# Where the skip term and the gating product of a state-space layer are computed, and how often the decay sums are formed

### Which function is being tuned?

```python
proj = x @ W_in.T                      # z (512), xBC (640), dt (4)
xc = silu(conv(xBC))                   # depthwise, 4 taps
x_ssm, B_ssm, C_ssm = split(xc)        # 4 heads of 128; 64; 64
dt = softplus(dt_raw + dt_bias)
A = -exp(A_log)
y = _ssd(x_ssm, dt, A, B_ssm, C_ssm) + x_ssm * D[:, None]   # D: one number a head
y = y * rsqrt(mean(y * y) + EPS)
out = y * silu(z) @ W_out.T
```

### What was edited?

The skip term D*x is written by ScalarE into g, one head of the sequence at a time, before y is there; the diagonal matmuls and their constant go. VectorE adds bY to g. ScalarE squares the sum out of g, and GpSimd multiplies g by sz. The running sums of dt*A and the totals are formed for all four tiles of a sequence at once, with three matmuls in place of twelve, one copy out of PSUM and one exponential.

```diff
 # TensorE, front
-                tr(bSM[:, P:2 * P], xc[:, par, 4, tile], ident[:])
-                dcol = dA[:, par, j * H:(j + 1) * H]
-                last = mm(bSM[:, 2 * P:2 * P + H], tri[:], dcol, start=True, stop=True)
-                for hl in range(2):
-                    last = mm(bSM[hl * N:(hl + 1) * N, 2 * P + H:2 * P + H + 2], ones[:, 0:N],
-                              dcol.rearrange("p (a b) -> p a b", b=2)[:, :, hl], start=True, stop=True)
+                last = tr(bSM[:, P:2 * P], xc[:, par, 4, tile], ident[:])
+                if j == 0:
+
+                    first_, tot, end = 2 * P, 2 * P + TILES * H, 2 * P + CUM
+                    mm(bSM[:, first_:tot], tri[:], dA[:, par], start=True, stop=True)
+                    for hl in range(2):
+                        last = mm(bSM[hl * N:(hl + 1) * N, tot:end], ones[:, 0:N],
+                                  dA[:, par].rearrange("p (n b) -> p n b", b=2)[:, :, hl], start=True, stop=True)
                 last.then_inc(small_ready, 1)
 # TensorE, back
                 if j > 0:
-                    pe.wait_ge(g_ready, at(s, TILES, j - 1))
+                    pe.wait_ge(ysum_ready, at(s, TILES, j - 1))
...
                 for h in range(H):
                     a, hl = divmod(h, 2)
-                    mm(bY[:, h * P:(h + 1) * P], dskip_diag[:, h], xc[:, par, h, tile], start=True, stop=False)
-                    last = mm(bY[:, h * P:(h + 1) * P], xd[:, b, h], Wt[:, b, h], start=False, stop=(j == 0))
+                    last = mm(bY[:, h * P:(h + 1) * P], xd[:, b, h], Wt[:, b, h], start=True, stop=(j == 0))
 # ScalarE; the exponential of sm[:, b, P:P + 6] at the end of seg_exp goes, with its waits
+            def cumulative_exp(s, par):
+
+                act.wait_ge(cb_ready, at(s, TILES, 0))
+                if some(s) or s >= 2:
+                    act.wait_ge(s_ready, at(s - 2, 3, 2))
+                    act.wait_ge(cs_ready, at(s - 2, 3, 2))
+                fn(ec[:, par], cum[:], ACT.Exp).then_inc(ec_ready, 1)
+
+            def skip(s, par, h):
+
+                act.wait_ge(xc_ready, at(s, 5, h + 1))
+                if h == 0 and (some(s) or s >= 2):
+                    act.wait_ge(projC_ready, 1 + at(s - 2, len(C_SLOTS), C_SLOTS.index("out1")))
+                fn(g[:, par, h], xc[:, par, h], ACT.Copy, scale=dsk[:, h:h + 1]).then_inc(skip_ready, 1)
...
-            def square(s, j):
-                act.wait_ge(y_ready, at(s, TILES, j))
+            def square(s, par, j):
+                act.wait_ge(ysum_ready, at(s, TILES, j))
...
-                fn(sq[:, j % 2].rearrange("p h q -> p (h q)"), bY[:], ACT.Square).then_inc(sq_ready, 1)
+                fn(sq[:, j % 2], g[:, par, :, j * P:(j + 1) * P], ACT.Square).then_inc(sq_ready, 1)
 # ScalarE, order of one iteration
                     scale_x(it, par, 0)
                     seg_exp(it, 0)
+                    cumulative_exp(it, par)
+                    skip(it, par, H - 1)
...
+                    skip(a, 1 - par, 0)
                     z_tanh(a, 0)
                 if hasB:
-                    square(it, 3)
+                    square(it, par, 3)
                 if hasA:
                     conv_tanh(a, 4)
+                    skip(a, 1 - par, 1)
                     z_tanh(a, 1)
                     z_tanh(a, 2)
+                    skip(a, 1 - par, 2)
                     z_tanh(a, 3)
 # GpSimd; gate stands behind sum_squares of each tile
+            def gate(s, par, j):
+
+                if j == 0:
+                    pool.wait_ge(sz_ready, at(s, 4, 3))
+                tile = g[:, par, :, j * P:(j + 1) * P]
+                tt(tile, tile, sz[:, par, :, j * P:(j + 1) * P], ALU.mult).then_inc(g_ready, 1)
 # VectorE
             def tile_out(s, par, j):
                 dve.wait_ge(y_ready, at(s, TILES, j))
-                dve.wait_ge(sq_ready, at(s, TILES, j))
-                if j == 0 and (some(s) or s >= 2):
-                    dve.wait_ge(projC_ready, 1 + at(s - 2, len(C_SLOTS), len(C_SLOTS) - 1))
-                tt(g[:, par, :, j * P:(j + 1) * P], bY[:].rearrange("p (h q) -> p h q", h=H),
-                   sz[:, par, :, j * P:(j + 1) * P], ALU.mult).then_inc(g_ready, 1)
+                if j == 0:
+                    dve.wait_ge(skip_ready, at(s, H, H - 1))
+                tile = g[:, par, :, j * P:(j + 1) * P]
+                tt(tile, bY[:].rearrange("p (h q) -> p h q", h=H), tile, ALU.add).then_inc(ysum_ready, 1)
```

More of the change, by code:

```diff
@@ L45 @@
 ROUNDS = CAP // 8
+CUM = TILES * (H + H // 2)
 SLOTS = [("ssq", "C"), ("sel", "D"), ("out0", "C"), ("out1", "C"), ("m8", "A"), ("dt", "A"),
@@ L105, in build @@
         dsk = sb("dsk", [P, H])
-        dskip_diag = sb("dskip_diag", [P, H, P])
         bias_b = sb("bias_b", [P, E])
@@ L140, in build @@
         cbm = sb("cbm", [P, 2, P])
-        sm = sb("sm", [P, 2, P + 6])
-        ec = sb("ec", [P, 2, 6])
+        sm = sb("sm", [P, 2, P])
+        cum = sb("cum", [P, CUM])
+        ec = sb("ec", [P, 2, CUM])
         Wt = sb("Wt", [P, 2, H, P])
@@ L269, in build @@
         ds_ready, s_ready = S_("ds_ready"), S_("s_ready")
-        y_ready, skip_made = S_("y_ready"), S_("skip_made")
+        y_ready, skip_ready, ysum_ready = S_("y_ready"), S_("skip_ready"), S_("ysum_ready")
         g_ready, sq_ready, sqh_step, ss_ready = S_("g_ready"), S_("sq_ready"), S_("sqh_step"), S_("ss_ready")
@@ L512, in back @@
                 if j > 0:
-                    pe.wait_ge(g_ready, at(s, TILES, j - 1))
+                    pe.wait_ge(ysum_ready, at(s, TILES, j - 1))
                 elif not isinstance(s, int) or s > 0:
-                    pe.wait_ge(g_ready, at(s - 1, TILES, TILES - 1))
-                tile = slice(j * P, (j + 1) * P)
+                    pe.wait_ge(ysum_ready, at(s - 1, TILES, TILES - 1))
                 pe.wait_ge(w_ready, at(s, TILES, j))
@@ L556, in project @@
                         pe.wait_ge(consts_ready, 2)
-                        pe.wait_ge(skip_made, 1)
                 if name == "dt":
@@ L898, in iteration @@
                     act.wait_ge(consts_ready, 2)
+                    act.wait_ge(abc_ready, 2)
                 if hasB:
-                    square(it, 0)
+                    square(it, par, 0)
                     scale_x(it, par, 1)
@@ L914, in iteration @@
                 if hasB:
-                    square(it, 1)
+                    square(it, par, 1)
                 if hasC:
@@ L932, in iteration @@
                 if hasB:
-                    square(it, 2)
+                    square(it, par, 2)
                     scale_x(it, par, 3)
@@ L1016, in later_constants @@
                 nc.gpsimd.memset(gsx[:], -BIG).then_inc(consts_ready, 1)
-                pool.wait_ge(abc_ready, 2)
-                tt(dskip_diag[:], ident[:].rearrange("p (o q) -> p o q", o=1).to_broadcast([P, H, P]),
-                   dsk[:].rearrange("p (h o) -> p h o", o=1).to_broadcast([P, H, P]), ALU.mult).then_inc(skip_made, 1)
             def decay_in(s, par, j):
@@ L1080, in iteration @@
                     sum_squares(it, par, 0)
+                    gate(it, par, 0)
                 if hasC:
@@ L1089, in iteration @@
                     sum_squares(it, par, 1)
+                    gate(it, par, 1)
                     decay_in(it, par, 3)
@@ L1096, in iteration @@
                     sum_squares(it, par, 2)
+                    gate(it, par, 2)
                     weigh(it, 3)
@@ L1101, in iteration @@
                     sum_squares(it, par, 3)
+                    gate(it, par, 3)
                 if hasA:
@@ L1238, in read_small, with decays @@
                     dve.wait_ge(w_ready, at(s, TILES, j - 2))
-                    dve.wait_ge(ec_ready, at(s, TILES, j - 2))
                 elif some(s) or s > 0:
                     dve.wait_ge(w_ready, at(s - 1, TILES, j + 2))
-                    dve.wait_ge(ec_ready, at(s - 1, TILES, j + 2))
                 stt(cbm[:, b], bSM[:, 0:P], 0.25, tri[:], ALU.mult, ALU.mult)
-                cp(sm[:, b], bSM[:, P:2 * P + 6]).then_inc(cb_ready, 1)
-            def decays(s, j):
+                if j == 0:
+                    if some(s) or s > 0:
+                        dve.wait_ge(ec_ready, at(s - 1, 1))
+                    cp(cum[:], bSM[:, 2 * P:2 * P + CUM])
+                cp(sm[:, b], bSM[:, P:2 * P]).then_inc(cb_ready, 1)
+            def decays(s, par, j):
                 b = j % 2
                 dve.wait_ge(ex_ready, at(s, TILES, j))
-                dve.wait_ge(ec_ready, at(s, TILES, j))
+                dve.wait_ge(cb_ready, at(s, TILES, j))
+                if j == 1:
+                    dve.wait_ge(ec_ready, at(s, 1))
                 if j < TILES - 1:
@@ L1254, in decays, with state @@
                     stt(cs[:, b], sm[:, b, N:2 * N].rearrange("p (o n) -> p o n", o=1).to_broadcast([P, H, N]),
-                        0.25, ec[:, b, 0:H].rearrange("p (h o) -> p h o", o=1).to_broadcast([P, H, N]),
```

(20 more changed lines are left out.)

### Where does the old version spend its time?

How to read it: one execution, slowest core, us unless ns; L and a number is a source line. 1 busy time by engine, 2 the same in 40 slices (tenths; PEclk the granted TensorE clock), 3 DMA queues, 4 the chain that set the end, 5 groups by cost and what they waited for, 6 DMA issues and landing times.

```text
span 807.0 us, 12056 instructions
## 1 busy us (share of the span) xinstructions
PE 656.0 (81%) x3221; PEld 432.3 (54%) x3221; DVE 531.0 (66%) x1641; ACT 290.9 (36%) x706; POOL 283.0 (35%) x307
## 2 busy tenths in 40 slices
PE   3658898899989899988989999978551888787893
PEld 2236475556647556645755765756431545454551
DVE  2546568976888896897888688866876433343330
ACT  3344443444444444553444444232010322222220
POOL 3233333423242323332324243231101445554442
PEclk9789898999999899998989999978875866667555
DMA  8001001011102102102010200200202566677642
GB/s 289 6 2 58 1 1 32 2 40 47 34 1 86 32 0 85 32 0 85 0 33 0 85 6 0 85 1 1 85 0 79 153 158 168 143 176 175 162 108 27
DMA packets 38505, 50.06 MB, mean 62 GB/s; under 512 B 4192, under 2 KB 33600, under 8 KB 38336
## 3 DMA queue, kind: packets, MB, share of 16 engines
q1 hardware_dynamic: 32320, 40.17, 16.3%
q0 software_dynamic: 6144, 9.44, 6.7%
HBM read 34.63 MB, written 13.93 MB: 60 GB/s over the span
## 4 chain that ended last, share of the span: by engine, by line
DVE 33%; PE 27%; DMA 18%; issue 14%; ACT 4%; POOL 1%; DVEq 1%; POOLq 1%; ACTq 0%; SPq 0%
DMA out_y<-g,sidxi 18%; PE bR L566 9%; DVE acc L1221 6%; PE bR L581 4%; PE bY L522 2%; DVE acc L1224 2%; PE bY L523 2%; DVE first L1429 2%; DVE sc L1322 2%; PE bSEG L476 1%; DVE dtv L1200 1%; DVE keys L1432 1%; DVE kfirst L1449 1%; PE bY L525 1%; DVE xr L1170 1%
## 5 line engine op out<-in xcount | busy, mean ns | idle before, releaser
L566 PE MATMUL bR<-xnT,win 128*128 128x512 f32 x288 | 155.6, 678 | 29.2 <-DVE acc L1224 27.5
L566 PEld LDWEIGHTS bR<-xnT,win 128*128 128x128 f32 x288 | 57.1, 213 | 90.1 <-issue 50.3
L1051 POOL TENSOR_TENSOR xc<-cth,acc 128x512 f32<-128x512 f32 x40 | 51.0, 1275 | 144.1 <-ACT cth L802 143.4
L1221 DVE SCALAR_TENSOR_TENSOR acc<-bR,cw,acc 128x511 f32<-128x511 f32 x80 | 59.8, 747 | 23.3 <-ACT acc L795 20.3
L1130 POOL DMA_INDIRECT out_y<-g,sidxi x32 | 50.9, 1591 | 67.5 <-DMA out_y<-g,sidxi 50.1
L1058 POOL TENSOR_TENSOR sq<-sq 128x256 f32<-128x256 f32 x32 | 23.3, 728 | 125.2 <-ACT sq L869 125.2
L581 PE MATMUL bR<-wout,g 128*128 128x256 f32 x256 | 63.0, 409 | 2.6 <-DVE ms L1289 2.6
L581 PEld LDWEIGHTS bR<-wout,g 128*128 128x128 f32 x256 | 52.2, 207 | 11.6 <-DVE ms L1289 3.4
L522 PE MATMUL bY<-xc,dskip_diag 128*128 128x128 f32 x256 | 54.3, 295 | 0.9 <-ACT csT L845 0.9
L735 PE MATMUL bY<-wdr,sz 96*128 96x256 f32 x128 | 54.4, 567 | 0.5 <-ACT sz L968 0.5
L523 PE MATMUL bY<-Wt,xd 128*128 128x128 f32 x256 | 51.3, 283 | 0.0
(11 more groups left out here) (193 smaller groups left out, 1412.8 us busy)
## 6 DMA issues: line engine op xcount, KB each, us to landing
wgu<-in_w_gate SPq DMA_DIRECT2D x32, 192.0 KB, 2.6
wgu<-in_w_up SPq DMA_DIRECT2D x32, 192.0 KB, 2.9
wdr<-in_w_down SPq DMA_DIRECT2D x32, 192.0 KB, 4.1
rows<-xr SPq DMA_DIRECT2D x8, 640.0 KB, 3.3
xin<-in_x SPq DMA_DIRECT2D x8, 512.0 KB, 3.7
xres<-in_x SPq DMA_DIRECT2D x8, 512.0 KB, 5.9
out_y<-yo SPq DMA_DIRECT2D x8, 512.0 KB, 4.8
win<-in_w_in SPq DMA_DIRECT2D x1, 1156.0 KB, 5.8
```

The source lines that it names most:

```text
L566: last = mm(dst[:], win[:, k, m * P:(m + 1) * P], xnT[:, k, :], start=(k == 0), stop=(k == KD - 1))
L1051: tt(xc[:, par, c], cth[:, n % 2], acc[:, n % 2], ALU.mult).then_inc(xc_ready, 1)
L1221: stt(a[:, k:L], src[:, 0:L - k], cw[:, c, 3 - k:4 - k], a[:, k:L], ALU.mult, ALU.add).then_inc(conv_step, 1)
```

### What were the times without the change?

| what | value |
|---|---|
| median of 3 runs | 803.64 us |
| profiled execution, span | 807.0 us |
| TensorE matmuls busy | 656.0 us (81%) |
| VectorE busy | 531.0 us (66%) |
| ScalarE busy | 290.9 us (36%) |
| GpSimd busy | 283.0 us (35%) |
| square of y, ScalarE, line 869 | 32 of 593 ns |
| g from bY and sz, VectorE, line 1280 | 32 of 690 ns |
| exponential of bSEG, ScalarE, line 825, from 120 to 500 us | 23 in 14.5 us |
| weighing, GpSimd, line 1042 | 32 of 1,320 ns |
| idle VectorE before line 1280, waiting for the square, from 120 to 500 us | 6.1 us |
| idle VectorE before lines 1251 and 1254, waiting for the exponential of line 835, same window | 4.1 and 2.1 us |

### What did the forecast say?

TensorE and VectorE were both taken as near their limit, VectorE tighter in sequences that take lists. Four sequences gaining 1 us and four gaining 5 us made 24 of 804 us: 780 us predicted, 758 to 800 with 8 chances in 10.

### What happened to the run time?

Change in run time: +3.8%.

The changed kernel took 832.62 us (median of 4 runs, 832.23 to 836.69); the kernel before, with a fourth run added to its three, 802.81 us. The medians lie 29.8 us apart. The ratio is put at 1.038, with a 95% interval from 1.034 to 1.042: slower by some 3.8%.

A forecast was written before the change was run, and what follows sets the result against it.

The forecast's parts named there:

- the round trip: ScalarE's square waits for VectorE's addition, next scaling and exponential behind: 2.7 us for 0.7, some 2 idle at tiles 0, 2.
- the 5 us of gain: Sequences without lists: TensorE's saving counts until VectorE fills up, about 5 us gained in each.
- ScalarE's copies: Four new copies a sequence on ScalarE, an engine under half busy; no time was charged for them.
- the 8.2 us: TensorE's saving a sequence: 6.5 us of diagonal matmuls and 1.7 us of small sums, at most 66 us in all.
- The strongest way to slower: 2.7 us at each of 32 tiles, TensorE held too: 86 us against 66 saved, near 824 us; slower by over 1%: 0.07.

### Why was the prediction wrong?

**The main cause.** The loss comes mainly from the square of y on ScalarE, which the change made to wait for VectorE's addition and left at its old place in ScalarE's queue. All that stood behind it waited as well: the scaling and the exponential of the next tile, a copy for the router, the tanh of the convolution and of z. With the four squares of a sequence moved behind such work, and nothing else altered, the kernel took 803.69 us and not 832.62: 28.9 of the 29.8 us. The other way round, the kernel before with only its square made to wait for VectorE's product (and TensorE for the square) took 825.33 us against 804.88, 20.4 us more. In both, ScalarE's wait ahead of the square goes with it: 22.8 us before, 64.0 in the changed kernel, 20.3 with the squares moved, 63.4 with only the dependency turned (all from 120 to 500 us). The Trainium skill, page "TensorE: Matmul & The Clock Gate", section "Architectural detail: the array is 16× 32×32, not 1× 128×128", states that ScalarE's queue is strictly first in, first out. The traces agree: after the square that waited 5.80 us the next instructions began at 289.26 and 289.74 us in program order.

**The step that failed: the round trip was seen, and priced too low.** The prediction named this very chain, from VectorE's addition over ScalarE's square, scaling and exponential to the next decays, and gave it 2.7 us in place of 0.7. One such gap, at tile 0 of a sequence, measured 2.2 us. What failed is the count. The prediction charged some 2 us of idle VectorE at tiles 0 and 2, and in the sequences without lists (those in which VectorE doesn't take the experts' lists of tokens) nothing of it shows in the 5 us of gain. Measured by moving the squares, the blocked queue cost 3.1 to 7.1 us in each of five iterations, 4.7 and 3.1 us in two without lists. The prediction left out tile 3, where the tanh of z stands behind the square (VectorE's waits for it were 7.6 us before, 11.6 with only the dependency turned, 16.4 after), and tile 1, where ScalarE stood 5.80 us in one sequence and TensorE waited for the router's copy (10.8 us in six waits; with only the dependency turned 2.5 us). It priced the path from the addition to VectorE's own next need, and not what else stands in the queue between them. VectorE's named waits rose by 20.8 us in five iterations, 4.2 us in each.

**ScalarE's copies were priced at nothing.** The prediction gave nothing for the four copies, because the engine was under half busy. One of them stood between VectorE's addition and the tanh of z; without them the changed kernel took 821.06 us, 11.6 less. Where an instruction stands mattered more than how busy its engine is.

**The gain came out near the forecast, in part by luck.** The prediction summed 24 us: 5 us in each sequence without lists and 1 us in the others, from 8.2 us of matmuls removed in each. The two parts of the change gained 8.4 us (the sums alone, 794.98 us) and 11.9 us (the diagonal matmuls taken out and nothing put in their place, 792.96 us), 20.3 us in all. Added up, they shortened two iterations without lists by 2.2 and 3.5 us and not by 5, and two with lists by 1.4 and 2.0 us. But the 8.2 us, "at most 66 us" in the run, count time twice. Three pairs of records of the kernel before, at a granted clock of 1.00:

```profile
287.20 0.39 PE L522 MATMUL bY<-xc,dskip_diag 128*128 128x128 f32 x2
287.43 0.39 PE L523 MATMUL bY<-Wt,xd 128*128 128x128 f32 x2
287.65 0.39 PE L525 MATMUL bY<-csT,S 128*128 128x128 f32 x2
```

Each matmul is listed with 0.39 us, and the next one begins 0.22 us after it. A group's busy time holds the overlap; TensorE's own doesn't. That fell by 33.1 us without the diagonal matmuls (656.0 to 622.9) and by 11.2 us with the sums alone (to 644.8), 44 us and not 66. In one iteration without lists, at a granted clock of 1.00 before and after, it fell by 2.9 us without the diagonal matmuls (58.63 to 55.73), where the prediction had 6.5, and the iteration by 0.5 us (63.40 to 62.90). The rest of the saving went into waits: TensorE's named waits grew by 13.9 us in five iterations, 37.7 of their 43.9 us for cs and acc of VectorE (cs is a decayed small product that TensorE transposes, acc the running sum of the convolution). TensorE was 92% busy and still not what set the period in either kind of iteration: it and VectorE hand work to each other many times in a fixed order. That bound had been seen for the sequences with lists only.

**The clock ate part of the saving, and was not the main cause.** Each alone, the two parts took 44 us from TensorE's busy time; together, in the changed kernel, they took 26.1 us (656.0 to 629.9). So the remaining matmuls took some 18 us longer there; those of line 566 went from 155.6 to 172.9 us. The mean granted clock of the profiled executions fell from 0.851 to 0.834, between the two levels of 1.2 and 2.4 GHz, while TensorE's busy share fell from 81% to 76% (in twenty more executions of the kernel before the clock lay between 0.846 and 0.881). But filler matmuls in the place of the old ones made it 840.42 us, though they raised the clock to 0.845 only, and the kernel with only the dependency turned had a clock of 0.868 and lost 20.4 us all the same.

**The strongest way to slower was near in size.** The prediction gave 824 us for it, with 7 chances in 100 for any time slower by over 1%, by way of 2.7 us at each of the 32 tiles, 86 us, against 66 us saved. The mechanism was the right one. That the sum came near is luck: the cost measured 20 to 29 us and not 86, and the gain that it had to outweigh was 20 us and not 66.

**Where the rest went.** With the squares moved the whole change only equals the kernel before, though its two parts gain 20.3 us alone. If these gains add up, the copies and GpSimd's product cost about 20 us even then; that is worked out and not measured. Part is seen: from 120 to 500 us, the kernel with the squares moved has VectorE's normalisation xr of line 1189 at 17.0 us, where it was 8.2 us before. How the rest divides between them was not tried, and no run took GpSimd's product away alone.

### What carries over to other kernels?

When a dependency is moved from one engine to another, look at what stands behind the waiting instruction in its queue: the price is the wait of all of it, not the path of one value. An instruction that has come to wait for a busy engine belongs behind the work that doesn't need it; here that was worth 28.9 us at no cost. Take a busy engine for the limit only after its work has been taken away once: 33 us of TensorE's 656 were worth 12. And take a group's matmul time from the distance between starts, 0.22 us here, and not from the durations of overlapping records, 0.39 us.

### What did the runs show of the hardware?

Two short VectorE instructions of this kernel, whose operands are all in SBUF, took as long as the GpSimd instruction beside them when they met one. In the kernel before (timeline, start us, us):

```profile
299.04 1.27 POOL L1051 TENSOR_TENSOR xc<-cth,acc 128x512 f32<-128x512 f32 x1 [2.97 <-ACT cth L802]
299.10 1.24 DVE L1353 TENSOR_SCALAR gm<-grp 128x32 f32<-128x32 f32 x1
300.38 0.18 DVE L1354 TENSOR_SCALAR gneg<-gm 128x32 f32<-128x32 f32 x1
```

And in the changed kernel, where GpSimd's instruction came a little later and met the next one:

```profile
311.30 0.18 DVE L1376 TENSOR_SCALAR gm<-grp 128x32 f32<-128x32 f32 x1
311.44 1.27 POOL L1059 TENSOR_TENSOR xc<-cth,acc 128x512 f32<-128x512 f32 x1 [1.79 <-ACT cth L802]
311.51 1.23 DVE L1377 TENSOR_SCALAR gneg<-gm 128x32 f32<-128x32 f32 x1
```

Of two instructions on 128 x 32 elements, the one that meets GpSimd takes 1.24 us and the other 0.18 us. The Trainium skill, page "SBUF — State Buffer", section "Who interferes with whom", states that GpSimd and a VectorE instruction in one of its 2-port modes exclude each other on a shared pair of ports, and that the one that issues first holds the pair for the whole instruction while the other fully blocks. The traces agree in the times: both began 0.06 or 0.07 us after GpSimd's instruction and ended 0.03 us after it. In which mode VectorE was, they do not show. With the squares moved, the 24 instructions of xr had a mean of 769 ns (407 before), as they fell beside GpSimd's instructions, here the weighing:

```profile
261.57 1.31 POOL L1050 TENSOR_TENSOR Wt<-Ex,cbm 128x512 f32<-128x512 f32 x1
261.68 1.99 DVE L1189 TENSOR_SCALAR xr<-x,mvc,nwc 128x256 f32<-128x256 f32 x3
```

So work put on GpSimd was not free for VectorE here, though the two share no data. On balance it cost VectorE little in the changed kernel (4.0 us of busy time in five iterations), as the mean of cs fell from 1386 to 946 ns while that of bd rose from 771 to 896 ns.

A second surprise stays open. At the turn of the loop VectorE paused 4.67 us in the changed kernel where it had paused 1.86 us before, with all that it waits for done by the trace (the profile calls it issue). That is some 3 of the 7.8 us by which this one period grew, and the pause was short again without ScalarE's copies (3.6 us in the five periods, against 6.5). What it is was not tried.
